# Layer 0's product tables with rows 528 bytes apart, and four small tiles in a hole of the working space

### Which function is being tuned?

```python
# layer 0
in_fts = jnp.einsum('ne,he->nh', inlayer2, W1)
f1 = in_fts @ w2 + b2
f2 = in_fts @ w3 + b3
logits = adj_mat * (f1[:, None] + f2[None, :])
bias_mat = -1000000000.0 * (1.0 - (adj_mat > 0).astype(jnp.float32))
coefs = jax.nn.softmax(jax.nn.leaky_relu(logits, 0.01) + bias_mat, axis=1)
x = _layernorm(x + coefs @ x)
# layer 1, evecs = adj
x_spec = evecs.T @ (x * mass[:, None])
e0 = jnp.exp(-evals0[:, None] * diffusion_time[0][None, :])
e1 = jnp.exp(-evals1[:, None] * diffusion_time[1][None, :])
coefs = (e0[:, None, :] * e1[None, :, :]).reshape(V0 * V1, C)
x = _layernorm(x + evecs @ (coefs * x_spec))
```

### Which lines change?

The distance between rows of `z` grows from 258 to 264 elements of fp16 (516 to 528 bytes); the products still stream 258. `z_region` grows by 1536 bytes. The row factors, the softmax weights `wj` and the mean of `x` (2048 bytes together) move from tiles of their own into bytes 22528 to 24576 of `misc`.

```diff
     Z = 2 * (C + 1)
     ZL = C + 1
+    ZP = Z + 6
...
-        z_region = sb("z_region", [P, T * 2 * Z * 2], u8)
-        z = z_region[:, :].bitcast(fp16).rearrange("p (t m c) -> p t m c", m=2, c=Z)
+        z_region = sb("z_region", [P, T * 2 * ZP * 2], u8)
+        z = z_region[:, :].bitcast(fp16).rearrange("p (t m c) -> p t m c", m=2, c=ZP)
...
+        row_pos, row_neg, wj = [misc[:, b:b + 512].bitcast(fp32).rearrange("p (m t) -> p m t", m=2)
+                                for b in (22528, 23040, 23552)]
+        xmean = misc[:, 24064:24576].bitcast(fp32)
...
-        row_pos = sb("row_pos", [P, 2, T], fp32)
-        row_neg = sb("row_neg", [P, 2, T], fp32)
         f2s = prep[:, 13 * P:13 * P + T]
-        wj = sb("wj", [P, 2, T], fp32)
         mass = sb("mass", [P, T], fp32)
-        xmean = sb("xmean", [P, C], fp32)
...
-                        last = pe.matmul(acc(par, m), m_8[:, m, k % 2, i // HL, :, i % HL], z[:, t, m, :],
+                        last = pe.matmul(acc(par, m), m_8[:, m, k % 2, i // HL, :, i % HL], z[:, t, m, 0:Z],
                                          start=(t == 0), stop=(t == T - 1))
```

More of the change, by code:

```diff
@@ L673, in finish @@
                     dve.wait_ge(x1_ready, ib)
-                    dve.scalar_tensor_tensor(tt[:, :], xmean[:, :], col[:, 0:1], u[:, 0:C], ALU.mult, ALU.add
+                    dve.scalar_tensor_tensor(tt[:, :], xmean, col[:, 0:1], u[:, 0:C], ALU.mult, ALU.add
                                              ).then_inc(fin, 1)
@@ L816, in _ @@
             compare(2, 1)
-            dve.tensor_copy(xmean[:, :], bank[2][:, 0:C]).then_inc(mean_ready, 1)
+            dve.tensor_copy(xmean, bank[2][:, 0:C]).then_inc(mean_ready, 1)
             row_block(1, 1, 0)
```

### Where does the old version spend its time?

The page is one execution under the profiler, slowest core; times in us unless marked ns, Lnnn a source line. Parts: engine busy times, 40 slices in busy tenths (PEclk is TensorE's granted clock), DMA queues, the critical chain, the costliest instruction groups (busy, mean ns, idle before and its releaser), DMA issues.

```text
span 1958.0 us, 46157 instructions
## 1 busy us (share of the span) xinstructions
PE 1901.7 (97%) x16848; PEld 1668.1 (85%) x16848; DVE 1313.8 (67%) x2710; ACT 834.9 (43%) x976; POOL 120.0 (6%) x206
## 2 busy tenths in 40 slices
PE   8479999999999999999999999999999999999999
PEld 4368888888888888888888888888888888888888
DVE  5889999999999999999994222322223555555553
ACT  0566677667667667667761100000001322222222
POOL 0001111111111111111110000000000000000000
PEclk9779999999999999999999999999999999999999
DMA  8569999999999999999977001400000121111111
GB/s 304 212 228 329 331 328 326 332 331 324 330 335 322 327 334 327 324 338 330 322 281 238 18 1 44 154 2 1 1 1 7 59 56 56 56 56 56 56 56 34
DMA packets 127258, 370.44 MB, mean 189 GB/s; under 512 B 12224, under 2 KB 65664, under 8 KB 94432
## 3 DMA queue, kind: packets, MB, share of 16 engines
q1 hardware_dynamic: 126896, 369.28, 54.2%
q0 software_dynamic: 160, 0.20, 0.1%
q10 hardware_dynamic: 144, 0.10, 0.1%
HBM read 327.49 MB, written 41.94 MB: 189 GB/s over the span
## 4 chain that ended last, share of the span: by engine, by line
PE 95%; DVE 3%; issue 1%; ACT 0%; DMA 0%; SPq 0%; DVEq 0%; ACTq 0%
PE bank L980 46%; PE bank L1019 23%; PE bank L1035 23%; PE bank L934 2%; PE bank L966 1%; DVE z_region L601 1%; DVE misc L595 1%; DVE misc L609 0%; ACT misc L403 0%; DMA z_region<-in_in2T 0%; PE bank L944 0%; DVE misc L617 0%; DVE misc L644 0%; ACT z_region L390 0%; DVE misc L627 0%
## 5 line engine op out<-in xcount | busy, mean ns | idle before, releaser
L980 PE MATMUL bank<-z_region,misc 128*128 128x258 f16 x8192 | 936.3, 275 | 19.0 <-DVE misc L644 14.0
L980 PEld LDWEIGHTS bank<-z_region,misc 128*128 128x128 fp8e4 x8192 | 804.9, 98 | 139.4 <-issue 14.6
L403 ACT ACTIVATE misc<-stage_region 128x2048 uint8<-128x2048 f32 x252 | 474.2, 1905 | 106.7 <-DVE misc L632 87.8
L1019 PE MATMUL bank<-y_region,f_region 128*128 128x256 f16 x4096 | 449.1, 273 | 4.0 <-DVE misc L836 2.2
L1035 PE MATMUL bank<-stage_region,f_region 128*128 128x256 f16 x4096 | 447.3, 273 | 0.0
L1019 PEld LDWEIGHTS bank<-y_region,f_region 128*128 128x128 fp8e4 x4096 | 401.5, 98 | 51.6 <-issue 4.5
L1035 PEld LDWEIGHTS bank<-stage_region,f_region 128*128 128x128 fp8e4 x4096 | 400.7, 98 | 46.5
L609 DVE TENSOR_SCALAR misc<-f_region,nf 128x4096 uint8<-128x4096 f32 x128 | 300.4, 2347 | 0.0
L644 DVE TENSOR_SCALAR misc<-misc 128x512 uint32<-128x512 uint32 x448 | 172.3, 420 | 21.0 <-issue 12.7
L506 ACT ACTIVATE misc<-bank 128x256 f32<-128x256 f32 x32 | 9.7, 388 | 392.1 <-PE bank L1019 392.1
L644 DVE TENSOR_SCALAR f_region<-z_region 128x2048 uint32<-128x2048 uint32 x44 | 53.1, 1225 | 159.0 <-PE bank L1019 159.0
(11 more groups left out here) (96 smaller groups left out, 1039.7 us busy)
## 6 DMA issues: line engine op xcount, KB each, us to landing
stage_region<-in_adj SPq DMA_DIRECT2D x256, 1024.0 KB, 7.3
aq_d<-misc SPq DMA_DIRECT2D x64, 256.0 KB, 3.7
lt_d<-misc SPq DMA_DIRECT2D x64, 256.0 KB, 7.5
z_region<-aq_d SPq DMA_DIRECT2D x16, 1024.0 KB, 7.9
misc<-lt_d SPq DMA_DIRECT2D x64, 256.0 KB, 2.6
z_region<-in_in2T SPq DMA_DIRECT2D x8, 1024.0 KB, 15.7
y_region<-in_x SPq DMA_DIRECT2D x4, 1024.0 KB, 17.5
xt<-in_x SPq DMA_DIRECT2D x64, 64.0 KB, 2.9
```

The lines of the kernel that those rows point to most:

```text
L403: act.activation(a[:, SLOT[k], :], stage[:, k, :], ACT.Copy, scale=float(3 << 2 * k)).then_inc(a_ready, 1)
L980: last = pe.matmul(acc(par, m), m_8[:, m, k % 2, i // HL, :, i % HL], z[:, t, m, :], start=(t == 0), stop=(t == T - 1))
L1019: last = pe.matmul(bank[4 - 4 * par + jt // 2][:, (jt % 2) * 2 * C:(jt % 2 + 1) * 2 * C], piece[:, k % RING, r, jt // HL, :, jt % HL], y[: ...
```

### What were the times without the change?

| | before |
|---|---|
| time, median of 3 runs | 1957.79 us (1956.89 to 1958.07) |
| the profiled execution | 1959.78 us, span 1958.0 us |
| TensorE matmul busy | 1901.7 us, 97% |
| TensorE weight load busy | 1668.1 us, 85% |
| VectorE busy | 1313.8 us, 67% |
| ScalarE busy | 834.9 us, 43% |
| GpSimd busy | 120.0 us, 6% |

### Faster or slower?

Change in run time: -0.78%.

| | before | after |
|---|---|---|
| time, median (lowest to highest) | 1957.93 us (1956.89 to 1958.85), 4 runs | 1942.91 us (1941.59 to 1943.28), 4 runs |
| ratio, 95% interval | | 0.9922 (0.9905 to 0.9939) |
| the profiled execution | 1959.78 us, span 1958.0 us | 1943.28 us, span 1941.5 us |
| VectorE busy | 1313.8 us | 1313.5 us |

What follows compares the result with a forecast made beforehand. The prediction took TensorE's stream of layer 0 products to bound the kernel where the change acts. Its sum was 8192 x 0 = 0 us of change, hence 1957.5 us, range 1939 to 1960 us.

Steps and rivals of the forecast that it cites:

- The products' own pace bounds layer 0, not loads or another engine: Layer 0 on TensorE: the product instruction itself sets the pace, 112.0 ns a product, 14.33 us for a block's 128 products.
- Five cycles a product are unexplained against layer 1's pace: Layer 0's products take 268.7 cycles, layer 1's 261.6; two more columns explain 2 of 7, leaving five cycles, 2.1 ns.
- A row touches the same number of units at both distances: Layer 0's reads of z rows: 512/unit + 1 units at 516 or 528 bytes apart, so no change, 0 us.
- The rival for faster: Layer 0's products: a start off the 16 bytes costs the five cycles; 17 us go, about 1940.5 us; chance of faster 0.34.
- The rival for slower: Layer 0's products: neighbouring rows share no unit, a cycle more at each start, 3.4 us, 1961 us; chance of slower 0.07.
- The moved tiles cost and bring nothing: Small tiles, read on VectorE and ScalarE under TensorE's busy stretch: read and written as often as before; no change in time.

### Why the prediction missed the gain

The main cause: in the kernel before, 3 of 4 products read a row that starts further into its 16 bytes of a partition's memory than the row just before it did, and each of those took 2.6 to 3.1 ns more than the 110.0 ns of the changed kernel, while the fourth, whose start steps back, took 0.8 ns less. Rows of 516 bytes, one behind the other, start 0, 4, 8, 12 and again 0 bytes past a multiple of 16, so three steps up come for one down. Rows 528 bytes apart all start alike. The numbers that show it: with the rows left 516 bytes apart and only the order of the two branches' products turned, which leaves one step up for three down, the kernel took 1943.94 us instead of 1958.08 us, nearly all that the change brings (1957.93 to 1942.91 us). And in that kernel's trace the products that step up, from 0 to 12, still take 113.3 ns to the next start, the others 109.2 or 109.3 ns.

Point by point:

- *The products' own pace bounds layer 0, not loads or another engine.* Right. A row block went from 14.757 to 14.517 us at a DMA share of 0.93 to 0.94, with VectorE at 96% instead of 94%, and nothing new waited.
- *Five cycles a product are unexplained against layer 1's pace.* Right, and the size held, though the forecast was that they stay: 112.0 ns became 110.0 ns, 264 cycles at the full clock of 2.4 GHz, 258 columns and 6. Layer 1's 256 columns take 109.0 ns, 261.6 cycles, 256 and 5.6. The page "TensorE: Matmul & The Clock Gate" of the Trainium skill, section "Wait — 56ns, not 53.3ns?", gives a warm stream of products columns / 2.4 GHz and about 2.5 ns; for 258 columns that is an estimate of 110.0 ns, and the changed kernel agrees with it, while the kernel before lay 2 ns above on average.
- *A row touches the same number of units at both distances, so nothing changes, 8192 x 0 = 0 us.* This is the step that failed. The count is indeed the same, but the cost does not hang on the count. It hangs on the step from one product's start to the next's, and the prediction looked at one product at a time. That 33 units of 16 bytes, 264 columns, came near the measured difference of 7 cycles was a coincidence: 33 units are touched after the change too, and the five cycles are gone. (The count of 512/unit + 1 holds for units of 4 bytes and more; for the argument that is enough.) "SBUF — State Buffer" of the Trainium skill, section "Specifications (TRN2)", has lines of 16 bytes and says that each cross to a new one pays. The 16 bytes agree with these runs; a charge for crossings would have left the time where it was, since the crossings inside a row are as many as before, and the changed kernel takes 110.0 ns a product with them.
- *The time stays at 1957.5 us, within 1939 to 1960 us.* The measured 1942.91 us lies in the range by luck: the lower bound came from the rival below, whose mechanism is wrong, and the forecast value is 14.6 us above the measured one. The 1957.5 us itself has no term behind it for being 0.3 us under the median before, 1957.79 us.
- *The rival for faster: a start off a multiple of 16 bytes costs the five cycles, 17 us, 1940.5 us.* The size was nearly right, 15.0 us, and the mechanism wrong: with all rows 4, 8 or 12 bytes off the multiple of 16 and 528 apart the kernel took 1943.33, 1942.99 and 1943.36 us, as fast as with rows on the multiple.
- *The rival for slower: neighbouring rows share no unit any more, and each product pays a cycle more.* It looked at the step between neighbours and had the sign wrong: rows that follow each other without a shared unit were the faster ones. With rows 520 bytes apart, where 1 in 2 products shares 16 bytes with the one before and also steps up, the kernel took 1952.72 us, between the two. Sharing as such is not the cause, as the 113.3 ns of the turned order show. The 1961 us of this rival also lay outside the prediction's own range.
- *The moved tiles cost and bring nothing.* Right: moved alone, with the rows 516 bytes apart, 1958.64 us against 1958.79 us.

The sum as it should have been: a block has 96 products that step up and 32 that step back; four of them in a row take 447.5 ns instead of 440.0 ns, which makes 0.240 us a block. The 61 blocks give 14.6 us, the stretch ahead of them 0.1 us, and the last 192 products, 21.64 us before and 21.28 us after, 0.4 us. The gap before layer 1 grew from 1.73 to 2.02 us and takes 0.3 us back, which leaves the 14.8 us by which layer 1 starts earlier.

How far the cause is shown: that the distance of the rows and the order decide, and a start that all rows have in common does not, is measured by kernels that differ in nothing else. That it is the step of the start within 16 bytes, and not the sharing of them, is read from the traces of these kernels after they had run. It fits every place in all of them, but one pair alone, from 0 to 12 in the turned order, tells it from sharing, and no kernel was built to test it. A step measured from the end of the row before, which lies 4 bytes further in its 16 than the start, would give the same pairs.

That the unit is 16 bytes follows from the paces. With 8-byte units rows 520 bytes apart would all start alike, and every second product takes 112.8 to 113.0 ns there. With 32-byte units rows 528 bytes apart would start at 0 and 16 in turn, and every second product would be slow; all take 109.9 to 110.1 ns. That only rows without a gap cost is out as well: rows 520 bytes apart have one of 4 bytes and cost. Why a step up takes longer was not measured.

### What carries over to other kernels?

When a stream of products runs slower than its columns and a few cycles, and a lighter load elsewhere does not speed it up, look at the step from one moving operand to the next: does the next start further into its 16 bytes than the last one did? Make the distance between rows a multiple of 16 bytes, so that all start alike, or, with no memory at all, read them in an order with fewer steps up; here the one-word turn of the order took the kernel to 1943.94 us and the padding to 1942.91 us. An argument that counts what one instruction touches says nothing of the seam between two. And a mean that is almost right can hide a wrong rule: 14.54 us a block against 14.52 us looked like a leftover, and only the products taken one by one showed that 1 in 4 was still slow.

### What did the runs show of the hardware?

- A product whose 258-column fp16 moving operand starts further into its 16 bytes than that of the product before takes 112.6 to 113.3 ns to the next start. It takes 109.2 or 109.3 ns where the operand starts less far in, and 110.0 ns where both start alike. The two need not be neighbours in memory.
- The start of a moving fp16 operand within 16 bytes, at 0, 4, 8 or 12, costs nothing where all operands start alike: 14.52 us a row block at each of the four.
- The cost appeared in no wait and in no busy share. TensorE was 100% busy at the full clock before and after, the mean duration of one product was 275 ns in both, and only the starts told it: 1792 instructions in 200 us before, 1821 after.
